# Two chunks' convolutions as products with diagonal matrices on TensorE, work moved to ScalarE, and new orders on every engine

## The chip, the cores and the metric

The kernel runs on all 8 cores of one Trainium2 chip. Each core takes 2 of the 16 batches and computes them alone; there is no exchange. The metric is the device time of the slowest core in microseconds, the median of the runs. VectorE is called DVE, ScalarE ACT, GpSimd POOL, TensorE PE and SyncE SP, as in the profile. Everything is float32 but the FFN's weights, which come as 4-bit codes.

## What is computed

Per batch, 192 tokens of 512 channels go through three stages:

```python
# 1 token stage: K = 2 Re sum_n C x exp(dtA l), for x as C (N = 64, l = 0..511)
h = tok(x)
# 2 gated delta rule, 16 heads
q, k, v = silu(conv4(xn @ wq)), silu(conv4(xn @ wk)), silu(conv4(xn @ wv))   # causal, depthwise, 4 taps
q, k = l2norm(q) * DK ** -0.5, l2norm(k)
beta = 2 * sigmoid(xn @ b_w.T + ...); g = -exp(A_log) * softplus(xn @ a_w.T + dt_bias)
for t: S = S * exp(g); S += k (v - k S) beta; o = q S
h = h + (rms(o) * silu(xn @ wg)) @ wo          # xn = layernorm(h)
# 3 FFN with fp4 weights
h = h + rmsnorm((silu(x2 @ wgate) * (x2 @ wup)) @ wdown)   # x2 = layernorm(h)
```

## The kernel before

All data stays in SBUF. The 192 positions are cut into 3 chunks of TC = 64, with both batches side by side, so that a chunk has 128 rows. A chunk c passes these pieces, each a small function of one engine; what an engine runs is a list written by hand (dve_order, act_order, pe_order, pool_order, sp_order), and semaphores tie them together. An engine that waits holds all that is behind in its list.

- Token stage: widths, inverse, turns, grown, weighted make coefficients for two ranges of positions (0: the first chunk, 1: the two others), angles(c), trig(c), powers and params(c) the starting values, then build(c, 0..7) fills a table of powers; PE's tokens(c, half) contracts it, ACT's evac moves it, DVE's rows_(c) transposes and adds it into htok, stats(c, 0) has its mean and variance. POOL's weights(0), weights(1) make the weights of the inputs and root(c, w) the inverse deviation.
- Projection: ACT centred(c), PE normalise(c) (a transpose), ACT columns(c) write xT; PE project(c, 0) gives keys and queries in PSUM bank 5, project(c, 1) values in bank 4, logits(c) the gates' inputs. Each half is 16 matmuls of 128x128, which the profile lists as 32 records.
- Convolution: ACT's taken(c, half) (L1203, L1206) copies the projections into cb behind 3 columns of history and multiplies tap 0 into cv; DVE's conv(c, half) (L850) adds the taps 1 to 3, three instructions for each of 4 tiles, and copies the last 3 columns to the front of cb (L855). ACT's keys(c) and values(c) apply Silu.
- Gates and decays: DVE logits, rates_; ACT gates, widen, decays; PE spread. Norms: PE norms, ACT norms, PE betas; DVE expand(c) (L882 on) writes kb and gam; masked(c) the masked decays dn; PE products(c); relate(c) (L908, L910) the triangular matrix and pb, a query matrix spread over two column halves with a 0/1 mask; invert, factors; then four steps of the recurrence, PE recur(c, s) with DVE solve(c, s) and carry(c, s) and ACT recur. squares, output(c), PE attend(c), DVE attend(c).
- FFN: PE hidden(c, j) for j in 0..5, down_first(c), down(c); DVE hidden and down.
- Unpacking of the FFN's weights: 9 pieces q. SP's load(q) brings codes and scales into one of two buffers, waiting until piece q-2 is used up; DVE's unpack(q) (L821 to L823) turns nibbles into fp8; scale(q, ...) on DVE (L830) and codes(q, ...) on POOL (L1077) multiply them with the scales into wgu (q = 0..3) or wdn (q = 4..8). Pieces 0 and 1 are all POOL's, 4 tiles each.

POOL's list before is weights(0), weights(1), root(0,0), codes(0) tiles 0 to 2, root(0,1), codes(0) tile 3, root(1,0), codes(1), one tile each of codes(2) to codes(5), the other roots and the downs. PE's list for the chunks 1 and 2 interleaves hidden(c-1, j) with the pieces of chunk c.

## Time and profile before

| | us |
|---|---|
| runs of the kernel before: median (3 runs) | 346.81 (345.7 to 348.03) |
| the profiled execution, its own time | 344.51 |
| its span, core 7, the slowest of 8 | 342.7 |
| spans of the other cores | 337.0 to 342.4 |

A profile is of one execution. The span reaches from the first to the last instruction of the slowest core, and the own time is 1.8 us longer. The page gives each engine's busy time, then a chain: from the last instruction back to what released it, or to the one before it on its engine. The timeline lists instructions with their starts; what stands in brackets is how long the engine had been idle and who ended it.

### The profile page before, as it was taken

The numbers are of one execution on the slowest core, as the hardware profiler recorded it, in microseconds if no ns is written. First come the engines' busy times: TensorE is split into PE (matmuls) and PEld (weight loads), VectorE is DVE, ScalarE is ACT, GpSimd is POOL, SyncE is SP. The second block draws the span as 40 slices with busy tenths as digits, with TensorE's granted clock in tenths as the row PEclk, the third lists the DMA queues.
The fourth block names the chain that finished last, engine by engine and source line by source line (L and its number), as shares of the span: only waits on it lengthen the run. The fifth ranks groups of instructions, "written<-read, shape, count | busy, mean of one in ns | idle before, by whom it ended". The sixth has DMA issues, their size and how long they took to land.

```text
span 342.7 us, 8743 instructions; the slowest of 8 cores (337.0 to 342.7 us)
## 1 busy us (share of the span) xinstructions
PE 209.9 (61%) x3684; PEld 171.2 (50%) x3684; DVE 237.9 (69%) x616; ACT 103.2 (30%) x228; POOL 42.7 (12%) x65
## 2 busy tenths in 40 slices
PE   0000205829036472896995665989999467989991
PEld 0000204819025331785995652468889355459940
DVE  4989999998987497599999978964759713110201
ACT  4240202478210304157403221154680403041100
...
DMA packets 6968, 10.91 MB, mean 32 GB/s; under 512 B 2192, under 2 KB 3472, under 8 KB 6928
## 3 DMA queue, kind: packets, MB, share of 16 engines
...
## 4 chain that ended last, share of the span: by engine, by line
DVE 50%; PE 26%; issue 12%; ACT 5%; DMA 2%; SPq 1%; POOL 1%; DVEq 0%; POOLq 0%; ACTq 0%
PE ps L1361 12%; DVE tab L786 4%; DVE scr L784 3%; DVE scr L934 3%; DVE cv L850 3%; DVE ps L783 3%; PE ps L1451 2%; PE ps L1505 2%; PE ps L1456 2%; PE ps L1467 2%; DVE wgu L830 2%; PE ps L1466 1%; DVE arena L937 1%; DVE scr L937 1%; PE ps L1446 1%
## 5 line engine op out<-in xcount | busy, mean ns | idle before, releaser
L1361 PE MATMUL ps<-x2T,wgu 128*128 128x128 f32 x528 | 64.9, 285 | 1.5 <-ACT cb L1203 0.8
L1361 PEld LDWEIGHTS ps<-x2T,wgu 128*128 128x128 f32 x528 | 63.3, 201 | 2.2 <-ACT cb L1203 1.0
L1373 PE MATMUL ps<-tab 128*32 128x32 f32 x384 | 5.2, 213 | 42.0 <-DVE tab L786 42.0
L1361 PE MATMUL ps<-xT,wqkv 128*128 128x128 f32 x192 | 26.3, 305 | 1.5 <-ACT xT L1185 1.5
L1361 PEld LDWEIGHTS ps<-xT,wqkv 128*128 128x128 f32 x192 | 25.6, 219 | 2.3 <-ACT xT L1185 2.3
L1373 PEld LDWEIGHTS ps<-tab 128*32 128x32 f32 x384 | 4.6, 125 | 43.2 <-issue 37.4
L1017 DVE TENSOR_TENSOR hid<-sg,ps 128x256 f32<-128x256 f32 (+1 forms) x18 | 7.0, 396 | 25.3 <-ACT sg L1319 25.1
L1087 POOL TENSOR_SCALAR stat<-stat 128x1 f32<-128x1 f32 x6 | 1.3, 222 | 162.7 <-DVE stat L841 162.6
L850 DVE SCALAR_TENSOR_TENSOR cv<-cb,consts,cv 128x128 f32<-128x128 f32 x72 | 20.6, 346 | 1.3 <-ACT cv L1206 0.9
L1361 PE MATMUL ps<-wo,arena 128*128 128x512 f32 x24 | 16.0, 828 | 8.6 <-DVE arena L1003 8.6
L1109 ACT ACT_TABLE_LOAD x16 | 20.5, 1283 | 1.0 <-PEq L1524 0.7
L1077 POOL TENSOR_TENSOR wgu<-code,scales 128x704 f32<-128x704 fp8e4 x10 | 16.7, 1688 | 25.8 <-DVE code L823 25.8
L1451 PE MATMUL ps<-arena 32*32 32x32 f32 x256 | 5.6, 234 | 22.5 <-DVE arena L973 21.3
L1505 PE MATMUL ps<-wdn,hid 128*128 128x512 f32 x36 | 18.4, 666 | 0.0
L1356 PE MATMUL ps<-consts,xn 128*128 128x128 f32 x24 | 5.2, 356 | 20.2 <-ACT xn L1176 16.4
L1288 ACT ACTIVATE arena<-ps 128x128 f32<-128x128 f32 x12 | 3.3, 278 | 47.1 <-PE ps L1451 47.1
L1451 PEld LDWEIGHTS ps<-arena 32*32 32x32 f32 x256 | 4.2, 142 | 23.8 <-DVE arena L973 22.3
L1169 ACT ACTIVATE ex<-ps,consts 128x256 f32<-128x256 f32 x12 | 7.0, 678 | 28.3 <-PE ps L1373 28.3
L1319 ACT ACTIVATE sg<-ps 128x256 f32<-128x256 f32 (+1 forms) x18 | 6.3, 365 | 27.7 <-PE ps L1361 27.7
L1361 PEld LDWEIGHTS ps<-wo,arena 128*128 128x128 f32 x24 | 6.2, 271 | 16.8 <-DVE arena L1003 8.9
L1356 PEld LDWEIGHTS ps<-consts,xn 128*128 128x128 f32 x24 | 3.5, 178 | 22.2 <-ACT xn L1176 16.9
L1513 PE MATMUL ps<-wdn,hid 128*128 128x512 f32 x30 | 13.4, 592 | 0.0
...
## 6 DMA issues: line engine op xcount, KB each, us to landing
...
```

Source lines behind the costliest of these rows:

```text
L783: go(dve.tensor_tensor(m1, e[:, :, :, lo:lo + m], a, ALU.mult))
L784: go(dve.tensor_tensor(m2, e[:, :, :, lo - m:lo], b, ALU.mult))
L786: return dve.tensor_tensor(e[:, :, :, lo + m:lo + 2 * m], m1, m2, ALU.subtract)
L850: i = dve.scalar_tensor_tensor(rows(cv[:, m, :]), cb[:, m, :, q:q + TC], taps[:, m, q:q + 1], rows(cv[:, m, :]), ALU.mult, ALU.add)
L934: go(dve.tensor_tensor(pr[:, g], lhs[:, g].unsqueeze(2).to_broadcast(full), rhs[:, g].rearrange("p k j -> p j k").unsqueeze(1).to_broadcas ...
L1077: pool.tensor_tensor(tile, value, scales[:, q % 2, 0:tile.shape[-1]], ALU.mult).then_inc(pool_decoded, 1)
L1109: act.preload_act_table_set(name)
L1361: i = pe.matmul(dst, left(k), right(k), start=(k == 0), stop=(k == n - 1))
L1373: i = pe.matmul(ps[32 * s:32 * s + 32, 0, col:col + NB], e[:, 2:4].rearrange("p r e -> p (r e)"), e[:, 0:2].rearrange("p r e -> p (r e)"), ...
L1451: i = pe.matmul(ps[part, 7, P + DV * u:P + DV * u + DV], tri[c][part, NS * u + s, :], resid[part, u, :], start=True, stop=True)
L1505: pe.matmul(ps[:, 6, :], hid[:, k, :], wdn[:, k, :], start=(k == 0), stop=False)
L1513: i = pe.matmul(ps[:, 6, :], hid[:, k, :], wdn[:, k, :], start=False, stop=(k == KF - 1))
```

## The change

- For the chunks 0 and 1 (MIXED = 2) the convolution is a sum of four products with diagonal matrices on PE: mixed(c, half) multiplies, for each of 4 tiles, the diagonal of tap q with the columns q to q+63 of both batches in cb, and sums over q in PSUM, back into the bank from which taken(c, half) has copied. ACT's Silu reads the bank. ACT's diagonals(c) makes the 32 diagonals as ident times the taps: chunk 0's in the columns of wgu that belong to pieces 2 and 3, chunk 1's in wdn, where pieces 4 and 5 go. So scale and codes of pieces 2 and 3 wait for both mixed(0), those of 4 and later for both mixed(1). Chunk 2 keeps the DVE convolution.
- The history columns are copied by ACT, in taken(c, half).
- relate(c) on DVE writes one product dn = kk * dn; ACT's related(c) makes the two masked halves of pb of it. masked(c) waits for related(c-1).
- New orders. DVE: unpack(0) before rows_(0), unpack(1) and unpack(2) before expand(0), builds around squares(0), the scales and unpackings of the pieces 3 to 6 ahead of or behind expand(1), then params(2) and builds in the steps of recur(1). In full, from solve(1,1): build(2,0), carry(1,1), hidden(0,2), solve(1,2), build(2,1), build(2,2), unpack(7), carry(1,2), scale(7), solve(1,3), hidden(0,3), unpack(8), build(2,3), carry(1,3), squares(1), build(2,4), output(1), build(2,5), scale(8), hidden(0,4), hidden(0,5), attend(1), build(2,6), build(2,7), rows_(2). POOL: codes(0) whole and half of codes(1) ahead of root(0,1), the rest of codes(1) behind root(1,0). ACT: gates(0) before taken(0,0), norms and decays before trig. PE in chunk 1: project(1,0), project(1,1), logits(1), mixed(1,0), mixed(1,1), spread(1), norms(1), hidden(0,0), betas(1), hidden(0,1), products(1), hidden(0,2), hidden(0,3), opened(1), recur(1,0) to recur(1,2), hidden(0,4), recur(1,3), hidden(0,5), down_first(0), attend(1), tokens(2,0), down(0), second(1), tokens(2,1).

```diff
--- before.py
+++ after.py
...
+MIXED = 2
...
+            widths(1)
             params(0)
             build(0, 0)
             build(0, 1)
...
-            widths(1)
             inverse(1)
+            unpack(0)
             rows_(0)
             stats(0, 0)
             turns(1)
             grown(1)
+            logits(0)
+            rates_(0)
             weighted(1)
             angles(1)
-            conv(0, 0)
-            logits(0)
-            unpack(0)
-            rates_(0)
-            conv(0, 1)
+            unpack(1)
+            unpack(2)
             expand(0)
             masked(0)
...
             carry(0, 3)
+            build(1, 4)
             squares(0)
+            build(1, 5)
             output(0)
-            build(1, 4)
-            build(1, 5)
             build(1, 6)
             build(1, 7)
             attend(0)
             rows_(1)
...
             stats(1, 0)
-            unpack(2)
-            scale(2, 0, 3)
-            conv(1, 0)
-            logits(1)
+            scale(2, 0, 2)
+            angles(2)
+            scale(2, 2, 3)
             unpack(3)
             scale(3, 0, 1)
+            logits(1)
             rates_(1)
+            scale(3, 1, 3)
+            unpack(4)
+            scale(4, 0, 3)
+            unpack(5)
+            scale(5, 0, 2)
+            expand(1)
             hidden(0, 0)
-            scale(3, 1, 2)
-            conv(1, 1)
-            scale(3, 2, 3)
-            unpack(4)
-            scale(4, 0, 1)
+            scale(5, 2, 3)
+            unpack(6)
             masked(1)
             hidden(0, 1)
-            expand(1)
-            scale(4, 1, 3)
-            hidden(0, 2)
             relate(1)
             invert(1)
             factors(1)
             solve(1, 0)
-            unpack(5)
-            scale(5, 0, 1)
-            hidden(0, 3)
+            params(2)
             carry(1, 0)
-            angles(2)
+            scale(6, 0, 1)
             solve(1, 1)
-            scale(5, 1, 3)
-            unpack(6)
+            build(2, 0)
...
             codes(0, 2, 3)
-            root(0, 1)
             codes(0, 3, 4)
-            root(1, 0)
             codes(1, 0, 1)
             codes(1, 1, 2)
+            root(0, 1)
+            root(1, 0)
             codes(1, 2, 3)
             codes(1, 3, 4)
...
+            diagonals(0)
...
             output(0)
+            diagonals(1)
             evac(2)
             evac(3)
             lifted(0)
+            centred(1)
             second(0)
-            centred(1)
             columns(1)
             taken(1, 0)
...
+            logits(0)
             project(0, 0)
-            logits(0)
             project(0, 1)
+            mixed(0, 0)
+            spread(0)
             norms(0)
-            spread(0)
             betas(0)
+            products(0)
             opened(0)
-            products(0)
+            mixed(0, 1)
...
+            products(2)
             hidden(1, 3)
-            products(2)
+            opened(2)
             hidden(1, 4)
-            hidden(1, 5)
-            opened(2)
             recur(2, 0)
             recur(2, 1)
             recur(2, 2)
+            hidden(1, 5)
             recur(2, 3)
...
+        diagonal = [wgu[:, :, 2 * UPW:2 * UPW + NM * P].rearrange("p k (m r) -> p m k r", m=NM),
+                    first[:, 0:NM * TAPS * P].rearrange("p (m k r) -> p m k r", m=NM, k=TAPS)]
...
+                if q >= 2:
+                    dve.wait_ge(b_conv, min(2, q // 2))
+                    dve.wait_ge(b_vconv, min(2, q // 2))
                 for tile, value in coded(q)[POOL_TILES[q] + first_:POOL_TILES[q] + last_]:
...
-                first_, done, kept = ((0, b_conv, b_hist), (4, b_vconv, b_vhist))[half]
+                first_, done = ((0, b_conv), (4, b_vconv))[half]
                 for q in range(1, TAPS):
                     for m in range(first_, first_ + 4):
                         if q == 1:
-                            dve.wait_ge(b_tap, NM * c + m + 1)
+                            dve.wait_ge(b_tap, NM * (c - MIXED) + m + 1)
                         i = dve.scalar_tensor_tensor(rows(cv[:, m, :]), cb[:, m, :, q:q + TC], taps[:, m, q:q + 1], rows(cv[:, m, :]), ALU.mult, ALU.add)
                         i.then_inc(done, 1) if (q, m) == (TAPS - 1, first_ + 3) else go(i)
                     if q < TAPS - 1:
                         settle()
                 dve.wait_ge(done, c + 1)
-                dve.tensor_copy(cb[:, first_:first_ + 4, :, 0:HIST], cb[:, first_:first_ + 4, :, TC:TC + HIST]).then_inc(kept, 1)
 
             def logits(c):
 
...
                 dve.wait_ge(g_ei, c + 1)
+                dve.wait_ge(k_pb, 2 * c)
...
-                if c == 1:
-                    dve.wait_ge(r_o, NS)
-                if c == 2:
-                    dve.wait_ge(a_h, PIECES)
                 for h in range(2):
                     go(dve.scalar_tensor_tensor(e[:, h], kk[:, 0], minus[:, h:h + 1], dd, ALU.mult, ALU.mult))
-                for h in range(2):
-                    dve.scalar_tensor_tensor(pb[c][:, :, SUB * h:SUB * h + SUB], kk[:, 1], pair[:, h:h + 1], dn, ALU.mult, ALU.mult).then_inc(k_free, 1)
+                dve.tensor_tensor(dn, kk[:, 1], dn, ALU.mult).then_inc(k_free, 1)
                 settle()
                 step(dve.transpose(scr[:, C:2 * C], scr[:, 0:C]))
...
+                if q >= 2:
+                    pool.wait_ge(b_conv, min(2, q // 2))
+                    pool.wait_ge(b_vconv, min(2, q // 2))
...
+            def diagonals(c):
+
+                act.wait_ge(const_in, 16 * N_CONST)
+                act.wait_ge(a_set, 2 * c)
+                for m in range(NM):
+                    for q in range(TAPS):
+                        i = act.activation(diagonal[c][:, m, q], ident, ACT.Copy, scale=taps[:, m, q:q + 1])
+                i.then_inc(b_diag, 1)
+
             def taken(c, half):
 
                 ms_ = slice(4 * half, 4 * half + 4)
                 if half == 0:
-                    act.wait_ge(b_hist, c)
+                    act.wait_ge(b_conv, c)
                     act.wait_ge(g_kb, 2 * c)
                 else:
-                    act.wait_ge(b_vhist, c)
+                    act.wait_ge(b_vconv, c)
                     act.wait_ge(b_vs, 2 * c)
+                if c:
+                    kept = (b_hist, b_vhist)[half]
+                    act.activation(cb[:, ms_, :, 0:HIST], cb[:, ms_, :, TC:TC + HIST], ACT.Copy).then_inc(kept, 1)
+                    act.wait_ge(kept, c)
                 act.wait_ge(b_qkv, 2 * c + half + 1)
                 act.activation(cb[:, ms_, :, HIST:], ps[:, 5 - half, :].rearrange("p (m b t) -> p m b t", m=4, b=B), ACT.Copy).then_inc(b_cb, 1)
                 act.wait_ge(b_cb, 2 * c + half + 1)
-                for m in range(4 * half, 4 * half + 4):
+                for m in range(4 * half, 4 * half + 4) if c >= MIXED else ():
                     act.activation(rows(cv[:, m, :]), cb[:, m, :, 0:TC], ACT.Copy, scale=taps[:, m, 0:1]).then_inc(b_tap, 1)
 
             def keys(c):
                 tables(SILU)
                 act.wait_ge(b_conv, c + 1)
-                act.activation(cv[:, 0:4, :], cv[:, 0:4, :], ACT.Silu).then_inc(b_silu, 1)
+                src = cv[:, 0:4, :] if c >= MIXED else ps[:, 5, :].rearrange("p (m r) -> p m r", m=4)
+                act.activation(cv[:, 0:4, :], src, ACT.Silu).then_inc(b_silu, 1)
                 act.wait_ge(b_silu, c + 1)
                 act.wait_ge(k_kg, 2 * c)
                 act.wait_ge(k_qg, 2 * c)
@@ -1219,7 +1242,8 @@
                 act.wait_ge(b_vconv, c + 1)
                 act.wait_ge(k_vt, c)
                 for g in range(HH):
-                    src = cv[:, 4 + 2 * g:6 + 2 * g, :].rearrange("p h (n i) -> p h n i", i=SUB)
+                    src = cv[:, 4 + 2 * g:6 + 2 * g, :] if c >= MIXED else ps[:, 4, 256 * g:256 * g + 256].rearrange("p (h r) -> p h r", h=2)
+                    src = src.rearrange("p h (n i) -> p h n i", i=SUB)
                     act.activation(vs[:, 8 * g:8 * g + 8, :].rearrange("p n (h i) -> p h n i", i=SUB), src, ACT.Silu).then_inc(b_vs, 1)
...
+            def related(c):
+
+                act.wait_ge(k_free, c + 1)
+                if c == 1:
+                    act.wait_ge(r_o, NS)
+                if c == 2:
+                    act.wait_ge(a_h, PIECES)
+                for h in range(2):
+                    act.activation(pb[c][:, :, SUB * h:SUB * h + SUB], dn, ACT.Copy, scale=pair[:, h:h + 1]).then_inc(k_pb, 1)
...
+            def mixed(c, half):
+
+                pe.wait_ge(b_diag, c + 1)
+                pe.wait_ge(b_cb, 2 * c + half + 1)
+                for m in range(4):
+                    i = product(rows(ps[:, 5 - half, m * P:(m + 1) * P]), lambda q: diagonal[c][:, 4 * half + m, q], lambda q: cb[:, 4 * half + m, :, q:q + TC])
+                i.then_inc((b_conv, b_vconv)[half], 1)
```

## Rows read from the trace of the kernel before

**Rows 1.** The page, part 1: busy us, share of the span, instructions.
```profile
PE 209.9 (61%) x3684; PEld 171.2 (50%) x3684; DVE 237.9 (69%) x616; ACT 103.2 (30%) x228; POOL 42.7 (12%) x65
```

**Rows 2.** The page, part 4: the chain that ended last, share by engine.
```profile
DVE 50%; PE 26%; issue 12%; ACT 5%; DMA 2%; SPq 1%; POOL 1%; DVEq 0%; POOLq 0%; ACTq 0%
```

**Rows 3.** The page, part 5: groups; busy, mean ns | idle before.
```profile
L850 DVE SCALAR_TENSOR_TENSOR cv<-cb,consts,cv 128x128 f32<-128x128 f32 x72 | 20.6, 346 | 1.3 <-ACT cv L1206 0.9
...
L1109 ACT ACT_TABLE_LOAD x16 | 20.5, 1283 | 1.0 <-PEq L1524 0.7
```

**Rows 4.** The timeline: start us, us, engine, line, out<-in; the first 20 us.
```profile
2.12 0.43 SPq L592 DMA_DIRECT2D shift<-in_shift  x1
...
19.68 0.23 DVE L734 TENSOR_SCALAR ps<-wdn 128x64 f32<-128x64 f32 x1 [0.34 <-DVE consts L724]
```

**Rows 5.** Line L1206: duration ns min/median/max of the scaled copies.
```profile
L1206 ACT ACTIVATE cv<-cb,consts x24: 384/387/405, 63.5 to 247.1; 128x128 f32<-128x128 f32 x24
```

**Rows 6.** DMA issues: count, KB each, us from issue to landing.
```profile
shift<-in_shift SPq DMA_DIRECT2D x1, 1.0 KB, 5.3
```

**Rows 7.** The timeline of all engines, 52 to 99 us.
```profile
52.73 0.23 POOL L1087 TENSOR_SCALAR stat<-stat 128x1 f32<-128x1 f32 x1
...
63.52 1.28 ACT L1206 ACTIVATE cv<-cb,consts 128x128 f32<-128x128 f32 x4
...
68.39 0.58 DVE L821 TENSOR_SCALAR code<-code,shift 128x704 int32<-128x704 int32 x1
...
70.55 4.48 POOL L1077 TENSOR_TENSOR wgu<-code,scales 128x704 f32<-128x704 fp8e4 x3 [16.57 <-DVE code L823]
...
70.97 1.12 DVE L872 TENSOR_SCALAR arena<-arena 128x16 f32<-128x16 f32 x1 [0.51 <-ACT arena L1249]
...
78.49 5.34 PE L1361 MATMUL ps<-xT,wg 128*128 128x128 f32 x32
...
78.90 0.68 DVE L882 TENSOR_TENSOR arena<-cv,arena 128x512 f32<-128x512 f32 x1
...
85.17 1.14 DVE L908 SCALAR_TENSOR_TENSOR scr<-ps,consts,arena 128x256 f32<-128x256 f32 x2 [1.25 <-PE ps L1437]
...
98.86 0.29 DVE L973 TENSOR_TENSOR arena<-ps,arena 128x128 f32<-128x128 f32 x1 [0.20 <-DVE arena L961]
```

**Rows 8.** Stretches: length, PE, PEld, DVE, ACT, POOL busy (count), PEclk, DMA, GB/s.
```profile
56.73:62.70 5.97, 5.96 (x34) 5.97 (x34) 5.66 (x18) 0.00 (x0) 0.00 (x0) 1.00 0.00 1
63.42:67.20 3.78, 3.78 (x34) 3.62 (x33) 3.71 (x12) 2.68 (x9) 0.00 (x0) 1.00 0.00 0
193.59:197.30 3.71, 3.71 (x21) 3.49 (x17) 3.06 (x14) 0.44 (x2) 0.00 (x0) 0.50 0.40 110
```

**Rows 9.** The timeline of DVE, 100 to 150 us.
```profile
131.39 1.25 DVE L807 STREAM_TRANSPOSE scr<-ex 128x1024 f32<-128x1024 f32 x1 [0.43 <-ACT ex L1169]
...
140.90 1.01 DVE L821 TENSOR_SCALAR code<-code,shift 128x704 int32<-128x704 int32 x1 [5.21 <-DMA scales<-in_gus]
```

**Rows 10.** The timelines of PE and of SP's queue, 120 to 135 us.
```profile
121.29 6.13 PE L1361 MATMUL ps<-wo,arena 128*128 128x512 f32 x8 [4.33 <-DVE arena L1003]
...
133.93 0.47 SPq L603 DMA_DIRECT2D code<-in_gup  x1
```

**Rows 11.** The timeline of DVE, 150 to 260 us.
```profile
167.36 0.68 DVE L882 TENSOR_TENSOR arena<-cv,arena 128x512 f32<-128x512 f32 x1
...
184.80 0.29 DVE L973 TENSOR_TENSOR arena<-ps,arena 128x128 f32<-128x128 f32 x1 [0.20 <-DVE arena L961]
...
229.95 1.25 DVE L807 STREAM_TRANSPOSE scr<-ex 128x1024 f32<-128x1024 f32 x1 [2.60 <-ACT ex L1169]
...
239.59 0.17 DVE L872 TENSOR_SCALAR arena<-arena 128x16 f32<-128x16 f32 x1 [0.64 <-ACT arena L1249]
...
257.81 1.16 DVE L908 SCALAR_TENSOR_TENSOR scr<-ps,consts,arena 128x256 f32<-128x256 f32 x2
```

**Rows 12.** The timeline of POOL, one piece of codes(2).
```profile
144.66 2.23 POOL L1077 TENSOR_TENSOR wgu<-code,scales 128x704 f32<-128x704 fp8e4 x1 [1.39 <-DVE code L823]
```

143 lines of the change are left out of this document (74 added, 69 removed).

## The prediction, made before the changed kernel was run

> **What bounds the kernel now.** I read the busy times first, then the chain that ended last, then the timelines of the engines stretch by stretch. VectorE (DVE) is busy 237.9 us of the 342.7 us span [rows 1], and half of the chain is its work; TensorE (PE) holds 26%, gaps of issue 12%, ScalarE (ACT) only 5% [rows 2]. DVE runs nearly without a break to 272 us; from 306 us PE's hidden and down products set the end, and the change leaves those alone. So the question is how much earlier DVE comes through the three chunks. Two things in its way are the change's targets: the convolutions, 72 instructions, 20.6 us [rows 3], of which two chunks of three go, and the 5.21 us in which DVE waits for the code words of piece 2 at 140.90 [rows 9].
>
> The sum follows DVE: for each milestone its old start, what changed before it, its new start. Where another engine could be later, that engine is followed too.
>
> **Start: diagonals(0) on ScalarE.** ACT makes 32 copies of 128x128 with a per-partition scale. The same form in L1206 takes 387 ns alone [rows 5], and four take 1.28 us [rows 7], so 0.298 us from one to the next: 31 x 0.298 + 0.39 = 9.6 us. They can begin when consts and shift are in; shift is issued at 2.12 [rows 4] and lands 5.3 us later [rows 6], at 7.4. They end at 17.0; a table load (1.28 [rows 3]), trig(0) (1.44) and the sines (0.5) end at 20.2, where weighted(0) began at 19.68 [rows 4]. Cost: **+0.7 us**. widths(1) is only moved ahead of params(0): the builds come 4.8 us later, but rows_(0) stood behind widths(1) anyway, and the tokens and evacuations that were hidden under it end before the unpacking now in front of rows_(0) does.
>
> **To expand(0), old start 78.90** [rows 7]. unpack(0) now stands ahead of rows_(0). It takes 2.1 us (L821 starts at 68.39, POOL is released by L823 at 70.55 [rows 7]). POOL was busy with weights(1) until root(0,0) at 52.73 [rows 7], when the statistics had been ready for 3 us; the unpacking lies in that gap, and xn is late by the 0.7 alone. DVE then: statistics 53.1, turns(1) to 55.2, grown(1) 5.55 us, and with it POOL's four pieces of codes(0). How two such instructions meet is seen at 70.97, where an instruction of 16 elements took 1.12 us beside POOL's piece [rows 7] against 0.17 in chunk 2 [rows 11]; three of them made rates_(0) 3.3 us longer. I charge grown(1) 2.5 us for this (bounds 0 and the rival's 8.9) and take back the 3.3. logits(0) ends at 63.8, the gates take 0.6, rates_(0) ends at 65.6, weighted(1) (3.8) 69.4, angles(1) (2.8) 72.2, unpack(1) 74.3, unpack(2) 77.2 with 0.8 for POOL beside it. PE: one block of 16 products of 128x128 takes 3.78 us when the array has been running and 5.97 after idling [rows 8]. The diagonals' products have that shape; the old trace has none with a moving operand in two runs of 64, so I take 3.78, with 5.97 as the other end. xT is there at 57.4, logits and the two projections end at 67.9, mixed(0,0) at 71.6; Silu and Square 72.9, spread(0) and norms(0) on PE 74.8, Ln and Exp 76.4, with powers(1) and the two more table loads of this chunk beside other work. So DVE is later than the norms by 0.8 us, and **expand(0) starts at 77.2 (-1.7)**, with unpack(1) and unpack(2) already done.
>
> The Trainium skill speaks against those two extra loads: its page "ScalarE: Activation LUTs", section "What ACT_TABLE_LOAD costs", puts a switch at about 2.66 us, load and drain together. The trace shows 1.28 us and the next instruction 0.01 to 0.05 us behind it, so I hold to the row. By the page the Exp of chunk 0 would end about 1.4 us later, expand(0) at 77.8, and the sum would be 0.6 us worse; I give that 1 in 20, inside the forecast's own range.
>
> **To solve(0,0), old start 98.86** [rows 7]**.** The old trace has opened(0) (78.49 to 83.83) ahead of products(0) on PE, and DVE waits 1.25 us before relate(0) at 85.17 [rows 7]. Now products(0) goes first: kb at 78.9, the product at 80.2. DVE: expand 2.15, masked 0.45, params(1) 2.5 (trig(1) is ready at 79.8): relate(0) at 82.3 (-2.9). relate writes one 256-wide product instead of two (0.85 to 0.42 us); the spreading over pb goes to ACT, which is idle there: -0.4. mixed(0,1) ends on PE at 89.2, ahead of turned(0). **solve(0,0) at 95.5 (-3.3).**
>
> **To rows_(1), old 131.39** [rows 9]**.** The recurrence keeps its 16.7 us, builds taking unpack(1)'s place. build(1,4) and build(1,5) now stand around squares(0), cost 1.4 us on the path to o_of (119.4, old 121.2) and leave two builds instead of four for after it. PE's attend(0) after idling takes 6.13 us [rows 10], to 125.5: no longer hidden by builds, so DVE idles 2 us. ACT meanwhile makes diagonals(1), from 115.8 to 125.4; evac(2), tokens(1,1), evac(3) follow one another (1.2 + 0.8 + 1.2): **rows_(1) at 128.6 (-2.8)**, about 1.6 us of which the diagonals cost. htok's sum then is not stretched by POOL as it was (2.07 us against 1.03): statistics at 131.7 (-4.0), xT at 135.8.
>
> **To expand(1), old 167.36** [rows 11]**.** DVE's next wait is moved, not removed. codes(1,2) and codes(1,3) stand behind root(1,0) on POOL and end at 136.1; SP's load(3) waits for them. Old: load(2) issued from 133.93 [rows 10], unpacked from 140.90 [rows 9], 7.0 us. So unpack(3) can start at 143.2; scale(2) and angles(2) fill DVE to 138.7, then 4.5 us idle, with logits(1) queued behind. That costs little, as PE's b_ab comes at 145.8 (8.9 us of projection from 135.85, 1.0 of logits). unpack(3) and one scale end at 146.2 and logits(1) starts there, with conv(1,0) no longer ahead of it. Then rates_ (148.4), scale(3), unpack(4) (151.8). scale(4) may not overwrite what mixed(1,1) reads: mixed(1,0) and mixed(1,1) end at 149.5 and 153.2, so DVE waits 1.4 us. load(5), issued at 150.2, 4 to 5 us of issue and 2 us of landing, is there at 157: another 1.3 us. unpack(5), two scales: **expand(1) at 159.4 (-8.0)**; the norms are there at 157.6, as mixed(1,1) stands ahead of spread(1) on PE.
>
> **To rows_(2), old 229.95** [rows 11]**.** Behind expand(1) come a scale, unpack(6) and two hidden: relate(1) at 165.2, a shorter relate, then solve(1,0) at 178.5 (-6.3, old 184.80 [rows 11]). DVE's slots in this recurrence now hold params(2), builds, two unpackings: the slot with two builds and unpack(7) makes carry(1,2) 3.7 us late, that with unpack(8) and build(2,3) carry(1,3) 2.4 us. carry(1,3) ends at 199.6, o_of at 204.6. PE needs hidden(0,5) (3.7) and down_first(0) (5.3 to 7.7, I take 6.5) before attend(1): 211.5, DVE idle 3.6. Behind attend(1) come two builds instead of four, then tokens and evac(5): **rows_(2) at 219.2 (-10.7)**.
>
> **To the end.** The way to expand(2) is the same. products(2) now goes ahead of hidden(1,3), which held PE for a block of 3.8 us; relate(2) began at 257.81 [rows 11], 4.7 us after expand(2), now 2.9; with its own 0.4 less and hidden(1,2) behind it: -1.9. But hidden(1,5) stands between recur(2,2) and recur(2,3), where DVE has nothing else to do. Its 16 records took 3.71 us between two such steps in chunk 1 [rows 8]; less the 0.8 us gap of issue that it can cover: **+3.0**. down(1) on DVE moves into idle time ahead of hidden(2,0).
>
> Sum: -10.7 - 1.9 + 3.0 = -9.6 us. Span 342.7 to 333.1; the profiled execution's own time 344.51 to 334.9; the median of the runs shown lies 2.3 us above it: 346.81 - 9.6 = 337.2, say **337 us**.
>
> **Rivals.** *TensorE takes DVE's place.* mixed(0,0), mixed(1,0) and mixed(1,1) at the slow end, 5.6 to 6 us [rows 8]: 3 x 1.9 = 5.7 us later norms and scale(4), less the 0.8 of slack: 342. For it: the array idles before every chunk. Against: each of the three stands right behind a projection that has warmed it. 0.15.
>
> *The collision of POOL and DVE ends it (no gain or a loss).* POOL's pieces move from under the convolutions, which ran at their usual 346 ns [rows 3], to under grown(1), unpack(2), angles(2) and the scales. A piece takes 2.23 us when met [rows 12] (1.49 alone, 4.48 for three [rows 7]), so four take 8.9 us beside grown(1), 6.4 more than charged; 0.8 more at unpack(2), 1.5 on codes(1,2) and (1,3) and so on load(3), 2.5 at codes(3) and codes(4): 11.2 us, 348 us. It decides from 9.6 us on. Against: five of grown(1)'s steps read PSUM. 0.12. The Trainium skill's "SBUF — State Buffer", "Who interferes with whom", states such a lock: a DVE instruction with two SBUF inputs and a GpSimd one that reads SBUF exclude each other for the whole instruction. The 1.12 us agrees.
>
> *More than forecast.* hidden(1,5) warm (1.9 us), no charge on grown(1), fewer gaps of issue: 6 us better, 331. 0.10.
>
> **Numbers.** The forecast has 0.63, its own range 332 to 343. Within 1% of before (about what a measurement here can tell from none) is 343.3 to 350.3. Faster: 0.60 + 0.10 + half of 0.15 and a little of the second rival, 0.78; same 0.14, slower 0.08. The range 330 to 345 leaves out the collision's far part and the edges, some 0.18.
>
> **What would show it.** expand(0) near 77 and DVE busy up to it; L717 and L720 of grown(1) longer beside POOL; relate(0) with no wait on PE; a wait of 4 to 5 us ahead of unpack(3) at 143; scale(4) held by mixed(1,1) at 153; carry(1,2) late by some 4 us; rows_(2) near 219; one long step at recur(2,3). Wrong it would be if mixed takes over 5 us a block, if grown(1) takes over 10, or if PE's gaps of issue multiply with its 128 more records.

## The result, and the profile after

| | before | after |
|---|---|---|
| median of 4 runs each, us | 346.58 (345.7 to 348.03) | 336.99 (335.91 to 337.97) |
| ratio, 95% interval | | 0.9719, 0.9673 to 0.9764 |
| the profiled execution, us | 344.51 | 337.07 |
| its span, slowest core | 342.7 (core 7) | 334.9 (core 6) |

The forecast was 337 us. The time agrees; the steps agree less well, as the table below shows. Ratios, here and below, leave out executions in which one die was slowed, so a ratio can disagree with the medians beside it. The medians differ by 9.6 us, the profiled executions by 7.4. First the page: part 1 and part 4, which answer to [rows 1] and [rows 2], and the table loads of [rows 3].

```profile
PE 221.1 (66%) x3812; PEld 183.9 (55%) x3812; DVE 223.2 (67%) x559; ACT 122.2 (37%) x288; POOL 44.7 (13%) x65
...
PE 37%; DVE 29%; issue 16%; ACT 11%; POOL 3%; DMA 1%; SPq 0%; DVEq 0%; POOLq 0%; ACTq 0%
...
L1118 ACT ACT_TABLE_LOAD x18 | 23.1, 1283 | 1.0 <-PEq L1568 0.7
```

DVE's work is down from 237.9 to 223.2 us and its share of the chain from 50% to 29%. PE's share is up from 26% to 37%, ACT's from 5% to 11%, issue from 12% to 16%. The spans and mean granted clocks by core, before:

```profile
core 1: 337.0 us, clock 0.844
...
core 7: 342.7 us, clock 0.824
```

and after:

```profile
core 1: 329.5 us, clock 0.880
...
core 6: 334.9 us, clock 0.862
```

In the execution before, the cores 1, 3, 4 and 6 had 0.839 to 0.844 and 337.0 to 338.1 us, the others 0.823 to 0.830 and 339.3 to 342.7. After, all eight had 0.862 to 0.880. Within either kernel the cores of lower mean clock have the longer spans, by several us, so what follows also compares the better-clocked cores of each: before, the four at 0.84; after, all eight. Their clocks are not equal: of its span, a core spent 105 to 109 us at the lower level (granted 0.50, 1.2 GHz) before, and 78 to 89 us after, where PE is busier (221 us against 210). What this alone is worth was not measured.

The timeline of DVE after, core 6 (columns as in [rows 4]); the lines answer to [rows 7], [rows 9] and [rows 11]:

```profile
19.94 0.23 DVE L742 TENSOR_SCALAR ps<-wdn 128x64 f32<-128x64 f32 x1 [1.34 <-ACT wdn L1137]
...
57.62 4.67 DVE L728 SCALAR_TENSOR_TENSOR wdn<-wdn 128x128 f32<-128x128 f32 x6
...
73.59 1.95 DVE L829 TENSOR_SCALAR code<-code,shift 128x704 int32<-128x704 int32 x1
...
83.86 1.16 DVE L915 SCALAR_TENSOR_TENSOR scr<-ps,consts,arena 128x256 f32<-128x256 f32 x2
...
129.00 1.25 DVE L815 STREAM_TRANSPOSE scr<-ex 128x1024 f32<-128x1024 f32 x1 [0.30 <-ACT ex L1178]
...
144.33 0.59 DVE L829 TENSOR_SCALAR code<-code,shift 128x704 int32<-128x704 int32 x1 [2.96 <-DMA scales<-in_gus]
...
148.64 0.19 DVE L871 TENSOR_TENSOR arena<-ps,consts 128x32 f32<-128x32 f32 x1 [1.30 <-PE ps L1397]
...
155.96 2.85 DVE L841 TENSOR_TENSOR wdn<-code,scales 128x512 f32<-128x512 fp8e4 x3 [1.71 <-PE ps L1397]
...
200.49 0.29 DVE L979 TENSOR_TENSOR arena<-ps,arena 128x128 f32<-128x128 f32 x1 [3.10 <-PE ps L1490]
...
221.67 1.25 DVE L815 STREAM_TRANSPOSE scr<-ex 128x1024 f32<-128x1024 f32 x1 [2.13 <-ACT ex L1178]
...
278.88 0.29 DVE L979 TENSOR_TENSOR arena<-ps,tab 128x128 f32<-128x128 f32 x1 [5.96 <-PE ps L1490]
...
291.97 0.69 DVE L1013 TENSOR_TENSOR htok<-htok,ps 128x512 f32<-128x512 f32 x1 [5.91 <-PE ps L1397]
```

| start of | before, core 7 | forecast | after, core 6 | before, 4 cores at 0.84 | after, 8 cores |
|---|---|---|---|---|---|
| expand(0) | 78.90 | 77.2 | 78.26 | 78.52 | 78.39 |
| solve(0,0) | 98.86 | 95.5 | 97.12 | 97.27 | 96.86 |
| rows_(1) | 131.39 | 128.6 | 129.00 | 128.99 | 128.74 |
| expand(1) | 167.36 | 159.4 | 162.10 | 165.02 | 161.56 |
| solve(1,0) | 184.80 | 178.5 | 180.98 | 182.46 | 180.48 |
| rows_(2) | 229.95 | 219.2 | 221.67 | 226.95 | 220.59 |
| relate(2) | 257.81 | about 245 | 247.92 | 254.81 | 247.23 |
| solve(2,3) | 284.91 | | 278.88 | 281.48 | 277.46 |
| span | 342.7 | 333.1 | 334.9 | 337.35 | 332.45 |

The last two columns are medians. Cores of one execution differ by 1 to 2 us in a start (rows_(1) after: 126.70 to 129.00, span 329.1 to 334.9), so a difference below 1 us between two such medians shows nothing by itself. Read down them: chunk 0 gains nothing to speak of (0.25 us at rows_(1)), chunk 1 gains 6, relate(2) 7.6, then 3.6 go again by solve(2,3), and the spans differ by 4.9.

PE after, core 6: mixed(0,0), the gate projection, project(1,\*), mixed(1,\*), hidden(0,4), hidden(0,5) and hidden(1,5). hidden(c,5) is a half block, 16 records where the others have 32.

```profile
69.39 4.30 PE L1397 MATMUL ps<-cb,wgu 128*128 128x128 f32 x32
...
81.19 3.81 PE L1397 MATMUL ps<-xT,wg 128*128 128x128 f32 x32
...
137.58 10.20 PE L1397 MATMUL ps<-xT,wqkv 128*128 128x128 f32 x64 [0.75 <-ACT xT L1194]
...
148.43 7.39 PE L1397 MATMUL ps<-cb,wdn 128*128 128x128 f32 x64
...
194.50 5.53 PE L1397 MATMUL ps<-x2T,wgu 128*128 128x128 f32 x32
...
202.74 2.05 PE L1397 MATMUL ps<-x2T,wgu 128*128 128x128 f32 x16
...
274.38 3.78 PE L1397 MATMUL ps<-x2T,wgu 128*128 128x128 f32 x16
```

ACT after, core 6: diagonals(0), the Exp of chunk 0's norms, diagonals(1).

```profile
6.82 9.45 ACT L1208 ACTIVATE wgu<-consts 128x128 f32<-128x128 f32 x32 [1.51 <-DMA shift<-in_shift]
...
77.03 0.91 ACT L1266 ACTIVATE arena<-arena,consts 128x256 f32<-128x256 f32 x2
...
116.46 9.44 ACT L1208 ACTIVATE wdn<-consts 128x128 f32<-128x128 f32 x32
```

### The profile page after: what moved, and what is told of

Read it like the earlier page. It is cut to its first block, busy times and chain, and to the rows that moved or that the text cites. A ratio compares the mean times of both kernels' runs of the same rounds, so it can differ in the third digit from the quotient of the medians.

```text
span 334.9 us, 9041 instructions; the slowest of 8 cores (329.1 to 334.9 us)
## 1 busy us (share of the span) xinstructions
PE 221.1 (66%) x3812; PEld 183.9 (55%) x3812; DVE 223.2 (67%) x559; ACT 122.2 (37%) x288; POOL 44.7 (13%) x65
## 4 chain that ended last, share of the span: by engine, by line
PE 37%; DVE 29%; issue 16%; ACT 11%; POOL 3%; DMA 1%; SPq 0%; DVEq 0%; POOLq 0%; ACTq 0%
PE ps L1397 22%; DVE scr L940 3%; ACT wgu L1208 3%; PE ps L1557 3%; DVE tab L794 2%; ACT L1118 2%; PE ps L1495 2%; DVE scr L792 2%; PE ps L1500 2%; DVE ps L791 2%; PE ps L1549 2%; PE ps L1511 2%; PE ps L1490 2%; DMA shift<-in_shift 1%; PE ps L1510 1%
## 5 line engine op out<-in xcount | busy, mean ns | idle before, releaser
L1397 PE MATMUL ps<-xT,wqkv 128*128 128x128 f32 x192 | 27.5, 316 | 0.8 <-ACT xT L1194 0.8
L1397 PEld LDWEIGHTS ps<-xT,wqkv 128*128 128x128 f32 x192 | 27.0, 231 | 1.1 <-ACT xT L1194 1.1
L1549 PE MATMUL ps<-wdn,hid 128*128 128x512 f32 x36 | 16.8, 618 | 0.0
L1397 PE MATMUL ps<-wo,arena 128*128 128x512 f32 x24 | 14.6, 765 | 1.5 <-DVE arena L1009 1.5
L1557 PE MATMUL ps<-wdn,hid 128*128 128x512 f32 x30 | 14.0, 614 | 0.0
L794 DVE TENSOR_TENSOR tab<-ps,scr 128x512 f32<-128x512 f32 (+1 forms) x18 | 11.8, 656 | 0.6
L792 DVE TENSOR_TENSOR scr<-tab,ps 128x512 f32<-128x512 f32 x18 | 12.2, 680 | 0.0
```

Of the source, the lines that this page charges most:

```text
L792: go(dve.tensor_tensor(m2, e[:, :, :, lo - m:lo], b, ALU.mult))
L794: return dve.tensor_tensor(e[:, :, :, lo + m:lo + 2 * m], m1, m2, ALU.subtract)
L1397: i = pe.matmul(dst, left(k), right(k), start=(k == 0), stop=(k == n - 1))
L1549: pe.matmul(ps[:, 6, :], hid[:, k, :], wdn[:, k, :], start=(k == 0), stop=False)
L1557: i = pe.matmul(ps[:, 6, :], hid[:, k, :], wdn[:, k, :], start=False, stop=(k == KF - 1))
```

## The experiments

Each is the changed kernel with one edit, unless it says otherwise. "Upper cores" are those with a mean granted clock of 0.86 and more in all runs of the kernel (0.835 to 0.86 for before and e5, whose cores don't reach 0.86); with them stands the median of their spans. Starts given in the text are medians over such cores of the profiled execution (there, from 0.855 on). e1, e2, e3 and e5 ran on one chip, e0, e4, e7 and e8 on a second, e6, e9, e10 and e11 on a third; the row of before has its three sets in this order. Only the second chip has the unedited changed kernel beside its variants, and before alone differs by 1.1 us between the chips. Within the upper cores of e0 the span also falls by about 2.7 us for 0.01 of mean granted clock. So differences of about 1 us in the last column are not shown to be the edit's; the waits and the lengths of instructions in the traces are the firmer evidence.

| run | median us (range, runs) | ratio to before | upper cores: span (how many) |
|---|---|---|---|
| before, chips of the experiments | 347.32, 347.94, 347.21 | | 338.20 (14), 337.10 (13), 337.70 (5) |
| e0, the changed kernel again | 347.00 (341.88 to 352.01, 13) | 0.9947, 0.991 to 0.9985 | 331.10 (49) |
| e5, convolutions on DVE | 350.00 (345.40 to 356.32, 12) | 1.0007, 0.9962 to 1.0053 | 342.30 (53) |
| e10, chunk 1's on DVE | 342.94 (341.70 to 344.83, 4) | 0.9879, 0.9813 to 0.9944 | 332.80 (14) |
| e1, diagonals(0) later | 345.73 (336.27 to 346.71, 8) | | 330.00 (36) |
| e4, 4 of 32 diagonals(1) | 342.76 (333.74 to 355.74, 7) | | 329.65 (30) |
| e9, codes(0) later | 347.76 (346.61 to 348.04, 3) | | 332.40 (14) |
| e7, codes(1) later | 346.49 (334.87 to 349.73, 7) | | 330.90 (41) |
| e6, products later | 343.48 (340.02 to 346.93, 2) | | 332.05 (12) |
| e2, hidden(1,5) earlier | 344.27 (343.53 to 348.05, 7) | 0.9906, 0.9869 to 0.9942 | 328.85 (26) |
| e3, hidden(0,4) earlier | 345.71 (336.37 to 348.63, 6) | | 328.90 (28) |
| e8, e1 + e2 + e3 + e7 | 347.38 (332.32 to 350.37, 6) | 0.9582, 0.9528 to 0.9636 | 328.20 (30) |
| e11, e8 and all of codes(1) early | 334.87 (333.76 to 346.24, 5) | 0.9621, 0.959 to 0.9652 | 329.30 (34) |

### e0, the changed kernel on another chip

> The changed kernel once more, beside the others of this set on one chip: 337 us by every theory; it gives the others their baseline.

On this chip the slowest core's time hardly differs from before. The cores fall in two groups, 49 at 0.86 and more with 331.10 us, 46 at 0.81 to 0.835 with 342.05, in pairs (4 and 5, 6 and 7 and so on). Before has two groups here too: 112 of 136 core readings below 0.81 with 344.55 us, 13 at 0.835 to 0.86 with 337.1. With eight cores, one pair in the lower group sets the device time. One stretch of one execution, core 1 (span 332.9), columns as in [rows 8]:

```profile
145.00:178.00 33.00, 31.51 (x421) 30.61 (x419) 29.14 (x72) 17.60 (x39) 5.56 (x3) 1.00 0.17 41
```

and core 6 (span 345.0):

```profile
145.00:178.00 33.00, 33.00 (x361) 32.21 (x359) 27.60 (x69) 16.89 (x37) 5.55 (x3) 0.81 0.15 39
```

PE was granted 1.00 (2.4 GHz) on the one and 0.81 on the other, where it had no break at all. 0.81 is neither of the two usual levels. rows_(1) differs by little (medians 128.37 and 128.63), expand(1) by 2.3 us, rows_(2) by 7.2, the span by 13.7. So on a core of the lower group the changed kernel is bound by PE from chunk 1 on, and much of what DVE saved is lost there: 342.05 us against 344.55 for before's lower group, where the upper groups have 331.10 against 337.10. The traces show what the lower group of the changed kernel is: in the profiles of e0, e2, e4, e9 and e10 every core with a mean below 0.835 spent 92 to 132 us at a granted 0.81, and no other profiled core of any run more than 21. It comes by pairs: in e2 the cores 0, 1, 4 and 5 had it, 2, 3, 6 and 7 not for a moment. Before's profile has no such stretch; its four cores at 0.823 to 0.830 were longer at 0.50 instead, 116 to 121 us against 105 to 109. Of before's executions below 0.81 no trace was kept, and what grants a pair the 0.81 was not found.

### e5 and e10, the convolutions back on DVE

e5, with all the new orders kept:

```diff
-MIXED = 2
+MIXED = 0
+            conv(0, 0)
             angles(1)
             unpack(1)
+            conv(0, 1)
             unpack(2)
...
+            conv(1, 0)
             logits(1)
...
             unpack(4)
+            conv(1, 1)
-            diagonals(0)
-            diagonals(1)
-            mixed(0, 0)
-            mixed(0, 1)
-            mixed(1, 0)
-            mixed(1, 1)
```

> The changed kernel with all its new orders, but the convolutions of the chunks 0 and 1 back on DVE (MIXED = 0): conv(0,0) ahead of angles(1), conv(0,1) ahead of unpack(2), conv(1,0) ahead of logits(1), conv(1,1) behind unpack(4); no diagonals, no mixed. Theory 1, DVE's order of work is what bounds: four times 3.5 us of DVE come back, less the 1.3 us that diagonals(0) costs, the 1.3 us that DVE waits ahead of logits(1) and the 1.7 us ahead of scale(4): 9 to 10 us longer than the changed kernel, 346 to 347 us, so the new orders alone are worth nothing. Rival, the gain comes from the earlier loads and the orders, and the products give back what they save: 337 to 340 us.

The device time is that of the kernel before. The better-clocked cores are 4 to 5 us slower than before's (342.30 against 337.1 to 338.2): expand(0), now with two unpackings ahead of it, starts at 85.03 instead of 78.52, rows_(1) at 134.72 instead of 128.99. The orders without the products (the history columns and related(c) stay on ACT) are a loss, and the products are worth some 11 us on top of them (342.30 to 331.10), for two thirds of the 20.6 us of [rows 3]. The starts show the same: expand(0) is 6.7 us later than in e0, rows_(2) 12.8.

e10, MIXED = 1 and only chunk 1's convolutions back in the same places:

> MIXED = 1: only chunk 0's convolutions are products on PE; chunk 1's are on DVE again, half 0 ahead of logits(1), half 1 behind unpack(4); the 32 copies of diagonals(1) and 128 records on PE are gone. The convolutions of both chunks on DVE with the same orders came out at the time of the kernel before. Theory (DVE's time is what sets the end in both chunks, less what waits give back): rows_(1) comes 1.5 us earlier than in the changed kernel; then 6.9 us more on DVE, of which the wait of 3 us before unpack(3) hides nothing, since half 0 is behind it, and those ahead of logits(1), scale(4) and expand(1) some 1 to 2: expand(1) 3.5 to 4.5 us later than in the changed kernel, and the end 3 to 4 us later. Rival (chunk 1's part gives nothing, PE and load(3) bound it): within 1 us of the changed kernel.

rows_(1) came 1.5 us earlier (126.91 against 128.37), expand(1) 4.7 later (165.31 against 160.66), rows_(2) 5.2 later, a little more than theory 1 has it; the span only 2.7 later in the profiled execution and 1.7 over all runs, less than its 3 to 4. So both chunks pay at rows_(2), and part of chunk 1's gain is given back behind it. How much is left at the end is uncertain by about 1 us, as e0 ran on another chip.

### e1 and e4, the price of the diagonals

e1 moves diagonals(0) behind params(0) in ACT's list:

```diff
-            diagonals(0)
...
             params(0)
+            diagonals(0)
```

> The changed kernel with diagonals(0) behind params(0) on ACT, in a stretch where ACT has nothing to do for 19 us, instead of at its head. Theory: the 1.34 us that DVE waits ahead of weighted(0) goes and nothing else moves: 1.3 us shorter than the changed kernel, 335.7 us. Rival: the start is not what the later milestones hang on (POOL's weights(1) or PE's projection is), and the time stays at 337.0.

DVE's wait ahead of weighted(0) shrank from 1.06 to 0.34 us, and all starts up to rows_(2) came 0.7 to 0.9 us earlier than in e0. Against e2, on the same chip and unedited up to relate(2), it is 0.9 at expand(0), 0.3 at rows_(1) and 0.85 at rows_(2). The profiled cores end 0.35 earlier than e0's, which is within the spread.

e4 makes only 4 of chunk 1's 32 diagonals (the other 28 blocks hold whatever was there before):

```diff
-                for m in range(NM):
+                for m in range(NM if c == 0 else 1):
```

> The changed kernel with only 4 of the 32 diagonals of chunk 1 made (28 copies left out, so chunk 1's convolution is wrong in 7 of 8 tiles; ACT has 8.3 us less to do ahead of evac(2)). The prediction's step, that evac(2), tokens(1,1) and evac(3) follow one another behind the diagonals and 1.6 us of that is the diagonals' cost: 1.6 us shorter, 335.4. What the trace of the changed kernel says, that PE's attend(0) ends (126.96) as late as evac(2) (126.93): nothing gained, 337.0.

```profile
124.07 0.69 DVE L1013 TENSOR_TENSOR htok<-htok,ps 128x512 f32<-128x512 f32 x1 [1.40 <-PE ps L1397]
...
125.89 1.25 DVE L815 STREAM_TRANSPOSE scr<-ex 128x1024 f32<-128x1024 f32 x1 [0.18 <-ACT ex L1178]
```

rows_(1), the second line (core 7), waits 0.18 us for evac(3) instead of 1.2; its median is 126.70 against 128.37. So diagonals(1) cost 1.0 us there by the wait and 1.7 by the medians, of which 0.6 was there at attend(0) already, ahead of anything that the edit touches on DVE or PE; the profiled cores end 0.8 earlier.

### e9 and e7, POOL's pieces beside DVE

e9 holds codes(0) back until grown(1) is done:

```diff
                 pool.wait_ge(unpacked, q + 1)
+                if q == 0:
+                    pool.wait_ge(a_one, 2)
```

> POOL waits until grown(1) is done before codes(0); one wait more, nothing else. The theory (the six products of grown(1) with two inputs in SBUF are blocked by POOL's pieces): they take 1.9 us again instead of 4.7, logits(0) starts 2.7 us earlier (59.9 instead of 62.6), and the pieces now meet weighted(1), which reads PSUM in half of its instructions, angles(1) and unpack(1), which they lengthen by 2 to 5 us; expand(0) gains 0 to 1.3 us, since the norms' Exp, which follows the projections on PE, comes at about 77 whatever DVE does. The rival (the length of grown(1) is its own): no change at logits(0).

```profile
58.53 1.92 DVE L728 SCALAR_TENSOR_TENSOR wdn<-wdn 128x128 f32<-128x128 f32 x6
...
60.98 1.42 DVE L873 COPY arena<-arena 128x16 f32<-128x16 f32 x1
...
62.52 1.37 DVE L875 SCALAR_TENSOR_TENSOR arena<-arena 128x16 f32<-128x16 f32 x1
...
65.65 1.22 DVE L885 TENSOR_TENSOR arena<-arena,decay_rate 128x16 f32<-128x16 f32 x1
```

grown(1)'s six products (L728) take 1.92 us instead of 4.67, and logits(0) starts 2.6 us earlier from weighted(0) on. But now three instructions of 16 elements of logits(0) and rates_(0) (L873, L875, L885) take 1.2 to 1.4 us each beside POOL instead of 0.1 to 0.2, weighted(1) starts 1.6 us later, and expand(0) too, where 0 to 1.3 us of gain were expected. The collision was moved and not removed; grown(1) was the cheaper place.

e7 holds codes(1) back until the first solve:

```diff
                 pool.wait_ge(unpacked, q + 1)
+                if q == 1:
+                    pool.wait_ge(r_r, 1)
```

> The changed kernel with one more wait on POOL: codes of piece 1 don't start before the first step of the recurrence, so they no longer run beside unpack(2). Theory, the collision of POOL and DVE at unpack(2) is on the path: unpack(2) takes 2.1 us instead of 4.7, expand(0) starts 2.6 us earlier unless the norms hold it (their Exp ended at 77.9, so DVE would get only 0.3 us of it): 0.3 to 0.5 us shorter, 336.6. Rival, DVE alone sets it: 2 to 2.6 us shorter, 334.7. Third, the collision goes on the path again in the recurrence: 337 or more.

```profile
74.11 0.59 DVE L829 TENSOR_SCALAR code<-code,shift 128x704 int32<-128x704 int32 x1
...
77.18 0.69 DVE L892 TENSOR_TENSOR arena<-cv,arena 128x512 f32<-128x512 f32 x1 [0.99 <-ACT arena L1268]
...
97.15 1.79 DVE L792 TENSOR_TENSOR scr<-tab,coef 128x256 f32<-128x256 f32 x1
```

unpack(2)'s first line takes 0.59 us instead of 1.95, and the whole 2.1 instead of 4.6. Then expand(0) waits 0.99 us, for the Exp of the norms: it comes 1.1 us earlier (77.25 against 78.33), though 2.5 were freed. In solve(0,0)'s slot a build's product (L792) takes 1.79 us beside the same pieces, carry(0,0) is 0.8 us later than without the edit, and nothing is left at the end.

### e6, the products back behind the gate projection

```diff
-            products(0)
             opened(0)
+            products(0)
...
-            products(2)
             hidden(1, 3)
+            products(2)
```

> products(0) goes back behind opened(0) and products(2) back behind hidden(1,3); all else is the changed kernel. The theory (the new order on PE is worth its share): relate(0) waits again for PE as before (1.25 us there), so relate(0) and all behind it come 1.0 to 1.6 us later than the 83.4 to 83.6 of the cores at a granted clock of 0.86 and more; at relate(2) the wait grows from 0.5 to 0.8 us to about 2.3, another 1.6 us later at solve(2,0), of which some is hidden by hidden(1,5). The rival (products are hidden either way): no milestone moves by more than 0.3 us.

PE and DVE, core 2:

```profile
77.09 3.74 PE L1397 MATMUL ps<-xT,wg 128*128 128x128 f32 x32
80.76 1.29 PE L1481 MATMUL ps<-arena 32*32 32x32 f32 x128
...
83.28 1.15 DVE L915 SCALAR_TENSOR_TENSOR scr<-ps,consts,arena 128x256 f32<-128x256 f32 x2
...
246.75 1.17 DVE L915 SCALAR_TENSOR_TENSOR scr<-ps,consts,arena 128x256 f32<-128x256 f32 x2 [2.15 <-PE ps L1481]
```

At relate(0) both theories' question is answered by the first three lines: the gate projection takes 3.74 us when it comes straight behind the norms' products, products(0) start at 80.76, and relate(0) at 83.28 waits for nothing. Its median is 83.50 against 83.40 in e0. The rival is right there. At relate(2) the theory is: the wait is 2.15 us against 0.76 and solve(2,0) comes 1.8 us later, 0.4 of which was there at rows_(2) already; 0.35 is left in the span of the profiled cores.

### e2 and e3, the two FFN blocks inside the recurrences

e2:

```diff
+            hidden(1, 5)
             recur(2, 0)
             recur(2, 1)
             recur(2, 2)
-            hidden(1, 5)
```

with DVE's hidden(1,3) moved ahead of factors(2), so that the bank is free.

> The changed kernel with PE's hidden(1,5) ahead of recur(2,0) instead of between recur(2,2) and recur(2,3), and DVE's hidden(1,3), which frees its bank, ahead of factors(2). Theory: the step at recur(2,3), where DVE waited 5.96 us, falls back to the 1.7 to 2.4 us of the others, and the products run in time in which PE was idle: 3.5 to 4.2 us shorter than the changed kernel, about 333.2. Rival: part of that step is a gap of issue of PE that only moves to another step, and down_first(1) starts colder: 1.5 to 2.5 us shorter, 335.

The step of solve(2,3) is 4.2 us after solve(2,2) instead of 8.0, so the block cost 3.9 us there. Its 3.15 to 3.78 us are the length at the lower clock (core 0 of e0: granted 0.56 in this stretch; 3.78 us at 0.50 in the kernel after, core 6); the same half block takes 2.05 at 1.00, and 1.94 where e2 puts it (48 records in 5.68 us, 32 in 3.74). At attend(2) 2.2 are left, and 2.2 in the span. PE, core 0 of e0: hidden(1,5), the next products of the recurrence, down_first(1).

```profile
270.55 3.49 PE L1397 MATMUL ps<-x2T,wgu 128*128 128x128 f32 x16
...
274.91 0.45 PE L1495 MATMUL ps<-arena,tab 32*32 32x32 f32 x32 [0.49 <-DVE arena L979]
...
276.81 5.42 PE L1549 MATMUL ps<-wdn,hid 128*128 128x512 f32 x12
```

PE, core 3 of e2, the same products and down_first(1) without the block ahead of them:

```profile
270.57 0.65 PE L1495 MATMUL ps<-arena,tab 32*32 32x32 f32 x32 [0.45 <-DVE arena L979]
...
273.50 6.62 PE L1549 MATMUL ps<-wdn,hid 128*128 128x512 f32 x12
```

32 small products take 0.65 us instead of 0.45 and down_first(1) 6.62 instead of 5.42. The granted clocks of these stretches:

```profile
274.91:275.36 0.45, 0.45 (x32) 0.34 (x32) 0.15 (x1) 0.00 (x0) 0.00 (x0) 1.00 0.00 0
```

in e0, core 0, and in e2, core 3:

```profile
270.57:271.22 0.65, 0.65 (x32) 0.51 (x32) 0.14 (x1) 0.00 (x0) 0.00 (x0) 0.50 0.00 0
```

So behind the block PE is back at 1.00, and without it the clock rises only inside down_first(1); 1.7 us are paid back. It does not always come out so: on the fourth upper core of e0, core 3, the small products took 0.65 and down_first(1) 7.64 us behind the block too.

e3:

```diff
+            hidden(0, 4)
             recur(1, 0)
             recur(1, 1)
             recur(1, 2)
-            hidden(0, 4)
```

with DVE's hidden(0,2) moved ahead of invert(1).

> The changed kernel with PE's hidden(0,4) ahead of recur(1,0) instead of ahead of recur(1,3), and DVE's hidden(0,2) ahead of invert(1). Theory: the 3.10 us that DVE waited ahead of solve(1,3) go; solve(1,0) is up to 1.2 us later, as DVE waits for sg ahead of invert(1) and PE's first product comes behind the block: 2 to 2.5 us shorter, 334.7. Rival: attend(1) is set by PE's down_first(0) and not by DVE, so that nothing of it is left: 337.

```profile
195.72 0.29 DVE L979 TENSOR_TENSOR arena<-ps,arena 128x128 f32<-128x128 f32 x1
...
211.17 0.69 DVE L1013 TENSOR_TENSOR htok<-htok,ps 128x512 f32<-128x512 f32 x1 [2.60 <-PE ps L1397]
```

The wait at solve(1,3), 2.94 us in e0, is gone (195.28 against 197.96). attend(1), the second line, now waits 2.60 us for PE instead of 0.62, so rows_(2) gains 0.9 only. One reason is again the clock: without hidden(0,4) just ahead of it, hidden(0,5) takes 3.1 to 3.8 us on the cores of e3 instead of 2.05 in e0 (granted 0.50 on core 4 of e3, 1.00 on core 0 of e0). The profiled cores' span gains 2.1; where the other 1.2 us behind rows_(2) come from was not found, and e0 ran on another chip.

### e8 and e11, put together

> All four moves together: diagonals(0) behind params(0), hidden(1,5) and hidden(0,4) ahead of their recurrences, codes of piece 1 beside the recurrence. If the stretches are independent, the sum of 1.3, 3.7, 2.3 and 0.4: 7.7 us shorter than the changed kernel, 329.3. If PE's down_first(0) or the norms set the milestones between: 5 us shorter, 332.

The edits overlap: 331.10 becomes 328.20 on upper cores, where the single gains add to 5.8 us. rows_(2) is 1.0 earlier, solve(2,3) 4.7, attend(2) 3.1. It is the shortest per core; in four of its six executions some core was below 0.82, and those took 347.3 us and more, the other two 332.3 and 334.6.

e11 adds to e8, on another chip:

```diff
             codes(1, 0, 1)
             codes(1, 1, 2)
+            codes(1, 2, 3)
+            codes(1, 3, 4)
             root(0, 1)
             root(1, 0)
-            codes(1, 2, 3)
-            codes(1, 3, 4)
```

> The four moves together (diagonals(0) after params' Exp, hidden(0,4) and hidden(1,5) ahead of their recurrences, POOL's piece 1 from solve(0,0) on), and all four tiles of piece 1 in one go ahead of the roots, so that load(3) no longer waits for POOL. Theory 1 (load(3) is what DVE waits for ahead of unpack(3)): unpack(3) starts 2.5 to 3 us earlier (139.7 instead of 142.6); logits(1) cannot, as PE's projections end at about 146, so the gain goes to scales and unpackings behind it and expand(1) comes 0.5 to 1.5 us earlier, bounded by the norms. The two more pieces beside the recurrence of chunk 0 cost 0 to 1 us. Span on cores at 0.86 and more: 326.5 to 328. Theory 2 (load(3) is late of itself): unpack(3) stays, span 328 or longer.

```profile
139.32 0.58 DVE L829 TENSOR_SCALAR code<-code,shift 128x704 int32<-128x704 int32 x1
...
148.61 0.19 DVE L871 TENSOR_TENSOR arena<-ps,consts 128x32 f32<-128x32 f32 x1 [6.29 <-PE ps L1399]
```

The wait ahead of unpack(3) is gone (138.90 against 142.58), so it was load(3) held by POOL's pieces. The time reappears in the next line, 6.29 us of wait for PE's b_ab. Meanwhile POOL's four pieces beside the recurrence of chunk 0 made carry(0,1) 1.9 us later and rows_(1) 2.2 (129.20 against 127.03): on upper cores e11 has 1.1 us more than e8. Its five device times have the lowest median of all, 334.87, with 4 of 40 core readings below 0.835; from five runs that can't be put down to the edit.

## Why the prediction was right or wrong

**The bound.** Right, on upper cores, that DVE's list set the way through the chunks: e5 and e10 put convolutions back on it and lose 11 us and 1.7 to 2.7 us there. On the lower cores of e0 it is PE from chunk 1 on.

**Start.** +0.7 us for diagonals(0): the copies took 9.45 us (forecast 9.6), weighted(0) started at a median of 20.05 us over the eight cores instead of 19.28, and e1 gives 0.7 to 0.9 back at expand(0). Right.

**To expand(0).** Forecast 77.2, measured 78.26. The 2.5 us charged to grown(1) were 2.7, in L728, whose operands are both in SBUF; the forecast named L717 and L720 (L725 and L728 now), and L725, which reads PSUM, kept its 1.63 us. The term that was mis-sized is "unpack(2) ends at 77.2 with 0.8 for POOL": it took 4.6 us, 2.5 more than alone. e7 shows that this is worth 1.1 us at most, since the norms' Exp ended at 77.9 anyhow. The gain of 1.7 that the forecast books here was 0.6 between the slowest cores and 0.1 between the better-clocked ones.

**To solve(0,0).** Forecast -3.3, measured -1.7, and -0.4 on the better-clocked cores. The step that failed is "DVE waits 1.25 us before relate(0) ... now products(0) goes first". The wait belonged to the four cores of lower clock (0.51, 0.72, 0.78 and 1.25 us); on the slowest the gate projection took 5.34 us [rows 7], at a mean granted clock of 0.69 in this stretch. The other four cores had no wait. PE and DVE before, core 1:

```profile
77.79 3.85 PE L1361 MATMUL ps<-xT,wg 128*128 128x128 f32 x32
...
83.26 1.15 DVE L908 SCALAR_TENSOR_TENSOR scr<-ps,consts,arena 128x256 f32<-128x256 f32 x2
```

There the same 32 records took 3.85 us, at 0.97, and relate(0) waited for nothing. e6 undoes the move and loses 0.1 us at relate(0); no core of its profile was in the lower group, so what the move is worth there is not shown.

**To rows_(1).** Forecast 128.6, measured 129.00; attend(0) on PE took 6.77 us (forecast 6.13), DVE idled 2.96 (2). The 1.6 us charged to the diagonals are 1.0 to 1.7 in e4. So the start is right; the gain is not. It was -2.8 in the forecast, -2.4 between the slowest cores and -0.25 between the better-clocked ones, which before were at 128.99 already.

**To expand(1).** Forecast 159.4, measured 162.10. unpack(3) came at 144.33 (forecast 143.2) behind a wait of 2.96 us, and e11 confirms its cause. b_ab came at 148.6 instead of 145.8, and DVE waited 1.30 us at logits(1), forecast as hidden. One mis-sized term is "8.9 us of projection": it took 10.20 (granted clock 0.71). The rest is that the projection started at 137.58 instead of 135.85, and most of that is a collision that the forecast has not: POOL's root(1,0), three small instructions, now stands beside DVE's scale(2) and takes 2.37 us instead of 1.24. Its middle one after, core 6, and before, core 7:

```profile
133.23 1.06 POOL L1098 TENSOR_TENSOR stat<-stat,consts 128x1 f32<-128x1 f32 x1
```

```profile
136.16 0.57 POOL L1089 TENSOR_TENSOR stat<-stat,consts 128x1 f32<-128x1 f32 x1
```

xn and xT wait for it, and load(3) for the pieces of codes(1) behind it in POOL's list. No run moved root(1,0) alone.

The other terms of the step: scale(4) waited 1.71 (forecast 1.4). mixed(1,\*) took 7.39 us for two blocks, so the 3.78 taken for one was right, and the 5.97 of the other end did not come.

**To rows_(2).** Forecast -10.7, measured -8.3, and -6.4 on the better-clocked cores. Besides what was carried along, a wait was missed: 3.10 us at solve(1,3), behind hidden(0,4), which took 5.53 us at a mean granted 0.68. The forecast let the slot's late carry hide it. e3 removes the wait, of which rows_(2) sees 0.9 us. Two terms behind it were too large and made good for most of the wait, which is luck: hidden(0,5) and down_first(0) were charged 10.2 us and took 2.05 + 5.32, so that DVE waited 0.62 us at attend(1) and not 3.6.

**To the end.** relate(2) came 3.05 us behind expand(2) (forecast 2.9), and e6 shows that products(2) is what shortened it (1.4 us more of wait there without the move). The +3.0 for hidden(1,5) was 3.9 at solve(2,3) and 2.2 at the end (e2): what was missing is that PE is back at the full clock for what comes behind the block.

**The sum and the time.** The steps gave -9.6 us of span; the trace gives -7.8, and -4.9 between the better-clocked cores (-6.0 on the chip of e0, 337.10 to 331.10). The rest of the 9.6 in the device times has to do with the clock: in the four runs after no core fell to the lower group, all 32 readings were at 0.856 and more, while before's one execution with its cores on record here had four of eight below 0.835. That its other three were like it or lower is likely from their times and not on record. The forecast took the slowest core's row for the kernel's, counted that core's waits as structural, and had no term for the clock. On another chip, e0, the same two kernels are 0.5% apart. So 4.9 to 6.0 of the 9.6 us are the change as the forecast reasons about it, and that with terms that missed by 1 to 3 us in both directions. That the sum landed on 337.0 is in good part luck.

**The rivals.** *TensorE takes DVE's place* was wrong as put (no mixed block at the slow end) and comes true in another way on the lower cores of e0: the two blocks mixed(1,\*) took 8.80 us there, at a granted 0.81 and not after idling, everything else on PE was slowed alike, and the span was 343 to 345 against the rival's 342. *The collision* was there, 2.7 us at grown(1), 2.5 at unpack(2) and 3.9 at angles(2) (L712, 4.92 us), but the last two lay largely under waits for the norms and for load(3). It also went the other way, at root(1,0), 1.1 us on POOL. Its bound of 8.9 us at grown(1) was far off. The 1.12 us that it calls in agreement belongs to L872, a tensor_scalar with one tensor as input, and is no example of an instruction with two inputs in SBUF; grown(1)'s L728 is one. *More than forecast* did not come; with e8's moves the upper cores get there.
